# A depthwise 5x5 aggregation on TensorE: groups of four taps against groups of four and one, and rows of an accumulator laid out by partition

**Profile.** One profiled execution on the slowest core, in us unless ns is written; L12 is line 12 of the kernel. 1 busy time (PEld: TensorE's weight loads), 2 busy tenths in 40 slices (PEclk: granted clock), 3 DMA queues, 4 the chain that ended last, 5 costly groups with the idle time before them and its releaser, 6 DMA issues. The chain is left out here.

```text
span 5242.9 us, 73143 instructions
## 1 busy us (share of the span) xinstructions
PE 4334.6 (83%) x22159; PEld 1683.8 (32%) x22159; DVE 2963.4 (57%) x5294; ACT 2179.1 (42%) x4005; POOL 1825.4 (35%) x1334
## 2 busy tenths in 40 slices
PE   5499999966799999999999999967999999566323
PEld 2133333324222222222222222233444444444222
DVE  4776776656777767676767677442000000667562
ACT  3322222226356656565656566652433434413000
POOL 1000000006457777676767677870000000303001
PEclk9799999988789999999999999988999999766655
DMA  1344444436712222222222222010000000213204
GB/s 69 68 108 93 112 106 95 97 95 226 178 16 31 40 34 31 31 33 31 31 31 31 31 31 31 7 67 17 0 0 0 0 0 0 100 48 126 74 0 140
DMA packets 208261, 296.25 MB, mean 57 GB/s; under 512 B 43943, under 2 KB 136109, under 8 KB 206525
## 3 DMA queue, kind: packets, MB, share of 16 engines
q1 hardware_dynamic: 179768, 256.87, 22.1%
q10 hardware_dynamic: 23808, 25.17, 1.3%
q0 software_dynamic: 4368, 10.07, 0.6%
HBM read 94.49 MB, written 69.73 MB: 31 GB/s over the span
## 5 line engine op out<-in xcount | busy, mean ns | idle before, releaser
L1596 DVE TENSOR_REDUCE at_mx<-at_side 128x1 f32<-128x512 f32 x2048 | 1294.9, 684 | 416.3 <-PE at_side L1499 405.4
L1670 ACT ACTIVATE at_P<-at_S 128x512 f32<-128x512 f32 x2048 | 1120.3, 599 | 750.9 <-PE at_S L1531 699.8
L1429 POOL TENSOR_TENSOR at_pairs<-at_P 128x2048 f32<-128x2048 f32 x256 | 1160.7, 4534 | 318.5 <-ACT at_P L1670 298.0
L1531 PE MATMUL at_S<-at_qo,at_ko 99*128 99x512 bf16 x2048 | 785.1, 388 | 76.8 <-ACT at_P L1670 75.7
L1499 PE MATMUL at_side<-at_ko,at_qo 96*128 96x512 bf16 x2048 | 789.5, 398 | 43.5 <-DMA at_ko<-qk 22.7
L1947 ACT ACTIVATE ff_hs<-ff_ph,ff_b 128x512 f32<-128x512 f32 x512 | 351.7, 687 | 524.4 <-PE ff_ph L1917 524.4
L1542 PE MATMUL at_num<-at_P,at_rvt 128*32 128x512 f32 x4096 | 551.3, 611 | 0.0
L1917 PE MATMUL ff_ph<-ffn_Y,ff_w 128*128 (+1 forms) x1024 | 524.8, 594 | 8.6 <-DMA ff_b<-in_b_dram 8.6
L1931 PE MATMUL ff_po<-ff_hs,ff_w2s 128*128 128x512 f32 x1024 | 522.6, 592 | 0.0
L777 DVE SCALAR_TENSOR_TENSOR la_dwq<-la_pad,la_taps,la_dwq 128x1024 f32<-128x1024 f32 x384 | 491.5, 1280 | 11.0
L1966 DVE SCALAR_TENSOR_TENSOR X<-ff_po,ffn_b2w,X 128x512 f32 (+1 forms) x32 | 24.0, 751 | 822.9 <-PE ff_po L1931 822.9
(11 more groups left out here) (411 smaller groups left out, 4484.0 us busy)
## 6 DMA issues: line engine op xcount, KB each, us to landing
la_rep<-la_pad SPq DMA_DIRECT2D x512, 162.2 KB, 3.6
qk<-ap_part SPq DMA_DIRECT2D x32, 768.0 KB, 3.7
at_qo<-qk SPq DMA_DIRECT2D x192, 128.0 KB, 4.6
at_ko<-qk SPq DMA_DIRECT2D x192, 128.0 KB, 7.7
n_ln_xs<-X SPq DMA_DIRECT2D x96, 256.0 KB, 2.3
u<-ap_us SPq DMA_DIRECT2D x32, 320.0 KB, 4.0
X<-in_x_dram SPq DMA_DIRECT2D x4, 2048.0 KB, 21.0
proj<-la_y POOLq DMA_DIRECT2D x32, 256.0 KB, 4.0
```

The lines of the kernel that those rows point to most:

```text
L1429: g.tensor_tensor(pairs[i % 2][:, :, :], P[a][:, :, :], P[a + 1][:, :, :], ALU.add).then_inc(pair_done, 1)
L1531: pe.matmul(S[n % RING][:, :], ko[u][:, h, j * C:(j + 1) * C], qo[u][:, h, half * CH:(half + 1) * CH], start=True, stop=True).then_inc(s_r ...
L1596: v.reduce_max(mx[:, n // 2, n % 2:n % 2 + 1], side[bank][:, :], AX.X).then_inc(side_saved, 1)
L1670: a.activation(P[k % SLOTS][:, i, :], S[(4 * k + i) % RING][:, :], ACT.Exp).then_inc(p_ready, 1)
```

**Timings so far.**

| what | value |
|---|---|
| median of three runs | 5239.08 us (5235.24 to 5241.88) |
| the profiled execution's own time, its span | 5244.53 us, 5242.9 us |
| PE busy | 4334.6 us, 83% of the span |
| DVE busy | 2963.4 us, 57% |
| ACT busy | 2179.1 us, 42% |
| L619 (groups of four taps), PE | 480.6 us busy, 4096 records |
| `la_rep<-la_pad` | 512 DMAs of 162.2 KB, 3.6 us to landing |

**Computes.**

```python
def _aggreg(qkv, w_dw, w_pw):        # 5x5 depthwise, then a grouped 1x1 in groups of 8 channels
    y = lax.conv_general_dilated(qkv, w_dw, (1, 1), [(2, 2), (2, 2)], feature_group_count=384, ...)
    yg = y.reshape(B, 48, 8, H, W)
    return einsum('gok,bgkhw->bgohw', w_pw, yg).reshape(B, C, H, W)

qkv = einsum('oc,bchw->bohw', w_qkv, x)                     # 384 channels out of 128
qkv_ms = concatenate([qkv, _aggreg(qkv, w_dw, w_pw)], axis=1)
q, k, v1 = relu(q), relu(k), concat(v, 1)                   # 32 heads of 8
vk = einsum('bhdn,bhen->bhde', v1, k)
out = einsum('bhde,bhen->bhdn', vk, q);  out = out[:-1] / (out[-1:] + 1e-15)
out = batchnorm(einsum('oc,bchw->bohw', w_proj, out)) + x
...
# experts: 16384 tokens, 8 experts, 128 tokens (m) for each
outputs = einsum('hmei,eio->hmeo', xf[idx], experts) * gate_values
s = zeros((N, 128)).at[idx].add(outputs);  c = zeros(N).at[idx].add(1.0)
x = x + s / (c + 1.0)
```

**Patch.** Four shifted copies now hold one row of four taps (columns 0 to 3), so that five groups apply columns 0 to 3 of all five rows to one chunk. The fifth column is done in five passes of 16 matmuls of 32x32: each of the four row groups of the array works for another chunk, and each of the four column groups for other channels. PSUM has four banks for the sums, and vk, the denominator and the projection share them. A batch has 25 slots where it had 32; the steps stand at other slots, and VectorE's 25 taps are listed at five slots instead of singly. In the last layer the zeroed array's rows are ordered by partition (4 KB of memory for a partition and batch), an extra instruction works out the rows' places, and four buffers take what is read back.

```diff
-PATTERN = ((0, 0), (0, 1), (0, 3), (1, 3))
-PLACES = ((0, 1), (0, 0), (1, -1), (1, 1), (2, 0), (3, -1), (3, 1), (4, 0))
-NG = len(PLACES)
+PATTERN = ((0, 0), (0, 1), (0, 2), (0, 3))
+PLACES = tuple((y, 0) for y in range(5))
+SINGLES = tuple((y, 4) for y in range(5))
+NF = len(PLACES)
+NG = NF + len(SINGLES)
+TAP_SLOTS = 4 * NF + len(SINGLES)
+FIRST_SINGLE = 2 * NF
...
-SLOT = {0: [("tp", "agg", 0), ("tp", "agg", 1)], 2: [("tp", "agg", 2), ("tp", "agg", 3)], 5: [("vk", "agg")],
-        8: [("den",), ("tp", "base", 0), ("tp", "base", 1)], 10: [("tp", "base", 2), ("tp", "base", 3)],
-        14: [("nr", 0)], 18: [("y", 0), ("nr", 1)], 22: [("y", 1), ("tp", "base", 4), ("tp", "base", 5)],
-        26: [("vk", "base")]}
+SLOT = {0: [("tp", "agg", 0), ("tp", "agg", 1)], 2: [("tp", "agg", 2), ("tp", "agg", 3)], 4: [("vk", "agg")],
+        6: [("den",), ("tp", "base", 0), ("tp", "base", 1)], 8: [("tp", "base", 2), ("tp", "base", 3)],
+        12: [("nr", 0)], 17: [("y", 0), ("nr", 1)], 21: [("y", 1), ("tp", "base", 4), ("tp", "base", 5)],
+        23: [("vk", "base")]}
...
-EARLY = 4
-BUSY = (5, 6, 8, 9, 10, 11, 14, 15, 18, 26, 27)
-TAP_AFTER = [g for g in range(4 * NG) if g not in BUSY]
+TAPS_AT = {4: 12, 6: 1, 12: 5, 17: 6, 21: 1}
+DRAIN_AT = {FIRST_SINGLE + len(SINGLES) - 1: (0, 1), TAP_SLOTS - NF - 1: (2,), TAP_SLOTS - 1: (3,)}
...
-        acc = [m.ps(f"acc{u}", [C, CH]) for u in range(2)]
+        acc = [m.ps(f"acc{u}", [C, CH]) for u in range(4)]
...
-        vkp = m.ps("vkp", [C, CH])
-        dp = m.ps("dp", [C, CH])
+        vkp = {"agg": acc[3], "base": acc[1]}
+        dp, yp = acc[2], acc[0]
...
+                def four_taps(b, n, c, g, last):
...
                     for j in range(4):
+                        done = pe.matmul(acc[c][32 * j:32 * j + 32, :], wagg[:, p - 1, j, g, :],
+                                         view(slice(0, C), p, h, j, *PLACES[g]),
+                                         start=(c < 2 and g == 0), stop=(c >= 2 and g == NF - 1))
...
+                def one_tap(s):
+                    y, x = SINGLES[s]
+                    for c in (2, 3, 0, 1):
+                        p, h = c // 2 + 1, c % 2
+                        rows = slice(32 * c, 32 * c + 32)
+                        for j in range(4):
+                            done = pe.matmul(acc[c][32 * j:32 * j + 32, :], wagg[rows, p - 1, j, NF + s, :],
+                                             view(rows, p, h, j, y - PATTERN[c][0], x - PATTERN[c][1]),
+                                             start=(c >= 2 and s == 0), stop=(c < 2 and s == len(SINGLES) - 1))
...
                 def batch(b, u, last):
-                    for t in range(EARLY):
-                        tap(b, u, t)
+                    t = 0
                     for i, steps in slot_work(first, last):
-                        if i in TAP_AFTER:
-                            tap(b, u, EARLY + TAP_AFTER.index(i))
+                        for t in range(t, t + TAPS_AT.get(i, 0)):
+                            tap(b, u, t)
+                        t += i in TAPS_AT
...
-                    sp.dma_start(D["res"][k * 16 * C:(k + 1) * 16 * C, :].rearrange("(t p) c -> p t c", p=C),
+                    sp.dma_start(D["res"].rearrange("(p t) c -> p t c", p=C)[:, 16 * k:16 * k + 16, :],
                                  zeros[:, :, :]).then_inc(zero_out, 16)
...
+                step(v.scalar_tensor_tensor(places[:, :], tok[:, :], float(NT), tile_of[:, :], ALU.mult, ALU.add))
...
-        rows = [m.sb(f"rows{u}", [C, TI, C]) for u in range(2)]
+        rows = [m.sb(f"rows{u}", [C, TI, C]) for u in range(4)]
...
-                    wait_if(sp, x_mm, 2 * b - 2)
-                    sp.dma_start(rows[u][:, :, :], D["res"][bass.ds(b * N, N), :].rearrange("(t p) c -> p t c", p=C))\
+                    wait_if(sp, x_mm, 2 * b - 6)
+                    sp.dma_start(rows[u][:, :, :], D["res"].rearrange("(p t) c -> p t c", p=C)[:, bass.ds(b * TI, TI), :])\
                       .then_inc(rows_in[u], 16)
```

More of the change, by code:

```diff
@@ L382 @@
 SIDE = 36
-PATTERN = ((0, 0), (0, 1), (0, 3), (1, 3))
-PLACES = ((0, 1), (0, 0), (1, -1), (1, 1), (2, 0), (3, -1), (3, 1), (4, 0))
-NG = len(PLACES)
+PATTERN = ((0, 0), (0, 1), (0, 2), (0, 3))
[5 more added lines that the diff above has]
+FIRST_SINGLE = 2 * NF
 SHIFTS = tuple(SIDE * y + x for y, x in PATTERN)
 MARGIN = 1
-REP = SIDE * SIDE + 2
+REP = SIDE * SIDE + 6
 PAD = MARGIN + REP + max(SHIFTS) + 2
@@ L408, in tap_weights @@
                 out[t, :, :, :, g] = w[:, :, :, y, x].transpose(2, 0, 1)
+    for s, (y, x) in enumerate(SINGLES):
+        seen.add((y, x))
+        out[:, :, :, :, NF + s] = w[:, :, :, y, x].transpose(2, 0, 1)
     assert len(seen) == 25
@@ L443 @@
 TAPS = 25
-EARLY = 4
-BUSY = (5, 6, 8, 9, 10, 11, 14, 15, 18, 26, 27)
-TAP_AFTER = [g for g in range(4 * NG) if g not in BUSY]
-assert EARLY + len(TAP_AFTER) == TAPS
+TAPS_AT = {4: 12, 6: 1, 12: 5, 17: 6, 21: 1}
+DRAIN_AT = {FIRST_SINGLE + len(SINGLES) - 1: (0, 1), TAP_SLOTS - NF - 1: (2,), TAP_SLOTS - 1: (3,)}
+assert sum(TAPS_AT.values()) == TAPS
 def slot_work(first, last):
-    for g in range(4 * NG):
+    for g in range(TAP_SLOTS):
         yield g, [s for s in SLOT.get(g, ()) if not (last if "base" in s else first)]
@@ L603, in project, with view @@
                         p, h = divmod(c, 2)
-                        wait_if(pe, acc_saved, n + c - 1)
-                        pe.matmul(acc[h][:, :], wqkv[:, p, :], X[:, bass.ds(b * N + h * CH, CH)],
+                        wait_if(pe, acc_saved, n + c - 3)
+                        if c == 3 and isinstance(b, int) and b == 1:
+                            pe.wait_ge(vk_saved, 1)
+                        pe.matmul(acc[(c + 2) % 4][:, :], wqkv[:, p, :], X[:, bass.ds(b * N + h * CH, CH)],
                                   start=True, stop=True).then_inc(acc_ready, 1)
-                def group(b, n, i):
-                    c, g = divmod(i, NG)
+                def view(rows, p, h, j, gy, gx):
+                    at = MARGIN + (gy + 16 * h) * SIDE + gx
+                    return rep[rows, p - 1, j, at:at + 16 * SIDE].rearrange("c (y x) -> c y x", x=SIDE)[:, :, 0:HW]
@@ L611, in group @@
+                def four_taps(b, n, c, g, last):
                     p, h = c // 2 + 1, c % 2
[L612 to L616, removed]
-                    for j in range(4):
-                        view = rep[:, p - 1, j, at:at + 16 * SIDE].rearrange("c (y x) -> c y x", x=SIDE)
-                        last = pe.matmul(acc[h][32 * j:32 * j + 32, :], wagg[:, p - 1, j, g, :],
-                                         view[:, :, 0:HW], start=(g == 0), stop=(g == NG - 1))
@@ L621, in group @@
-                    if g == NG - 1:
-                        last.then_inc(acc_ready, 1)
-                def queries(b, n):
+                    if g == 0 and c < 2:
+                        if h == 0:
+                            pe.wait_ge(rep_in[1], 256 * b + 256)
+                        wait_if(pe, acc_saved, n if last else n + c - 3)
+                    if g == NF - 1 and c == 1:
+                        pe.wait_ge(rep_in[2], 256 * b + 256)
+                        wait_if(pe, acc_saved, n)
+                        if not isinstance(b, int) or b:
+                            pe.wait_ge(den_read, b)
+                            pe.wait_ge(vk_saved, vk_aggregate(b - 1, False) + 1)
@@ new lines, in four_taps @@
+                    for j in range(4):
+                        done = pe.matmul(acc[c][32 * j:32 * j + 32, :], wagg[:, p - 1, j, g, :],
+                                         view(slice(0, C), p, h, j, *PLACES[g]),
+                                         start=(c < 2 and g == 0), stop=(c >= 2 and g == NF - 1))
+                    if c >= 2 and g == NF - 1:
+                        done.then_inc(acc_ready, 1)
+                def one_tap(s):
[7 more added lines that the diff above has]
+                                             start=(c >= 2 and s == 0), stop=(c < 2 and s == len(SINGLES) - 1))
+                        if c < 2 and s == len(SINGLES) - 1:
+                            done.then_inc(acc_ready, 1)
@@ L626, in queries, with taps_at @@
+                def taps_at(b, n, i, last):
+                    if i < FIRST_SINGLE:
+                        four_taps(b, n, *divmod(i, NF), last)
+                    elif i < FIRST_SINGLE + len(SINGLES):
+                        one_tap(i - FIRST_SINGLE)
+                    else:
+                        four_taps(b, n, *divmod(i - len(SINGLES), NF), last)
+                def queries(b, n, last):
                     pe.wait_ge(tap_done, TAPS * b + TAPS)
+                    wait_if(pe, y_saved, 2 * b)
@@ L627, in queries, with work @@
                     for h in range(2):
-                        wait_if(pe, acc_saved, n + 4 + h - 1)
+                        pe.wait_ge(acc_saved, n + 1 + h)
+                        if h == 1 and not last:
```

(68 more changed lines are left out.)

**Forecast.** TensorE was taken to bound the linear attention (busy 56.3 of 60.5 us). Saving 7.2 us in 15 batches and 6 in the last (114 us), plus 10 us at the end, gave 5239 - 114 - 10 = 5115 us; range 5085 to 5185 us.

**Outcome.** The edit saved 2.4% of the run time.

| | before | after |
|---|---|---|
| median | 5240.48 us (5235.24 to 5248.93, 4 runs) | 5113.82 us (5113.56 to 5118.60, 4 runs) |
| ratio, 95% interval | | 0.9759 (0.9742 to 0.9776) |
| span of the profiled execution | 5242.9 us | 5111.9 us |
| start of the last query product, from the span's start | 1113.59 us | 999.65 us |
| from the first read of the result rows to the end | 64.9 us (5178.0 to 5242.9) | 46.6 us (5065.3 to 5111.9) |

The forecast was 5115 us. Of the 131.0 us between the two spans 113.9 us had gone by the last query product, and 18.3 us went in the last stretch; what lies between them took 1.2 us more. The spans lie further apart than the medians (131.0 for 126.7 us), because the profiled execution of the kernel before took 5244.5 us, 4 us above its median.

A forecast was written before the change was run, and what follows sets the result against it.

The forecast's parts named there:

- 7 slots of 0.87 us: Linear attention, each batch: 25 slots where there were 32, so 6.1 us leave if a pass costs as much as a group.
- 0.3 us for each of two changes of the tile shape: Linear attention, each batch: two more changes of the tile shape on TensorE, an estimated 0.3 us each.
- 0.2 us for waits on shared banks: Linear attention, each batch: an allowance of 0.2 us for new waits on shared banks.
- A pass of 16 small tiles costs as much as a group of four taps: Linear attention, fifth column of taps: a pass takes about 0.87 us, like a group, extrapolated from eight 32x32 tiles.
- passes at twice the time of a group: Linear attention: partly limited passes would give about 5185 us, the range's upper end; no chance of its own given.
- The wait of 1.9 us for VectorE's last tap goes away: Before each query product: VectorE's 40.4 us fit in the shorter batch, its taps end before TensorE's last slots, freeing 1.9 us.
- the 6 us of the forecast: Linear attention, last batch: a gain of 6 us, where each of the 15 others was to gain 7.2 us.
- Reading the result rows back at the end in longer pieces and through four buffers gives 10 us: End of the kernel: TensorE's 58.8 us wait for rows shortens, the stores remain; 10 us taken off.
- 114 us forecast: Linear attention in total: 7.2 us in each of 15 batches and 6 in the last.
- The added instruction: Last layer: the additional instruction costs 0.2 us.
- the extrapolation from eight tiles to sixteen: Linear attention: eight 32x32 tiles begin their second halves 0.46 us after the first; sixteen were assumed to run together likewise.

**Why the prediction was right, and where its terms were off.**

The change made the kernel 126.7 us faster in the medians (5240.48 to 5113.82 us, ratio 0.9759); 5115 us had been forecast. **The main cause is that TensorE, which bounds the linear attention, applies the 5x5 taps in 25 slots for a batch and not in 32.** That is worth about 5.0 us in a batch, 70 us over the 14 distances between query products that are neither the first batch nor the last. Once its wait for VectorE is gone TensorE is busy all the time: for 49.13 us of a batch of 49.13 us.

The forecast took 7 slots of 0.87 us and a wait of 1.9 us off each batch, put 0.8 us on it for changes of the tile shape and new waits, and took 10 us off the end. The total came out within 2 us; that it came so close is luck, for errors of 8 to 18 us cancelled. For a batch in which the loop doesn't turn:

| step | us | from |
|---|---|---|
| before | 56.13 | its trace |
| VectorE's taps put at five slots | -1.60 | that alone: 54.53 |
| seven groups fewer, 0.875 us each | -6.12 | how closely groups follow each other in the trace (two halves of 0.4375 us) |
| five passes at 1.10 instead of 0.875 us | +1.13 | passes issued twice |
| projections over four banks | -0.33 | two banks put back: 49.46 |
| sum | 49.21 | measured: 49.14 |

No run exchanged the groups alone; their 0.875 us rest on the trace, and on the sum that comes out within 0.1 us. The forecast's 0.3 us for each of two changes of the tile shape and its 0.2 us for waits on shared banks are shown by no run. The traces have about 0.13 us above the cadence beside a change of shape (four groups 3.63 us, where four times 0.875 are 3.50), and the four banks gave 0.33 us instead of costing any.

*A pass of 16 small tiles costs as much as a group of four taps (four tiles of 128x32).* This step missed; but passes at twice the time of a group, which had set the upper end of the range, did not come either. With each pass issued twice the batch grew by 5.50 us, so a pass takes 1.10 us where a group takes 0.875 us. Over 80 passes that is 18 us which the forecast had counted as gained. The exchange still pays: five passes (5.5 us) do what twelve of the 32 groups did (10.5 us).

The Trainium skill, on the page "TensorEngine Tiling (Array Packing)", section "Key Properties", states that tiles operate independently and can load weights and multiply in parallel. The trace agrees in kind but not to the full: a pass, four times the records of a group, takes 1.26 times as long.

*The wait of 1.9 us for VectorE's last tap goes away, since VectorE's 40 us of work fit in the shorter batch.* Right in its outcome for the batches in the middle, not in its reason: the 40 us fitted in the 56 us of the kernel before as well, and there TensorE waited. What took the wait away is where the taps stand in VectorE's list: with only these put together at five slots in the kernel before it is gone, and a batch takes 54.53 us for 56.13 us. Missed at the end: in that same kernel the last batch took 50.45 us for 46.13 us. The last batch has no projections of a next one, so TensorE comes sooner to the products whose weights (`la_dw`) VectorE makes only after 12 taps. In the changed kernel it waits 4.14 us for them, shown by its timeline of the last batch (the time in brackets is the idle time before the row):

```profile
965.36 1.97 PE L634 MATMUL la_acc<-la_rep,la_wagg 128*32 128x512 f32 x16
971.47 0.62 PE L709 MATMUL la_acc<-la_qb,la_dw 128*32 128x512 f32 x1 [4.14 <-DVE la_dw L789]
...
972.35 4.47 PE L634 MATMUL la_acc<-la_rep,la_wagg 128*32 128x512 f32 x24
...
984.53 2.85 PE L634 MATMUL la_acc<-la_rep,la_wagg 128*32 128x512 f32 x24
```

Three groups right after this wait took 4.47 us and three later ones 2.85 us; the granted clock was 0.61 over the former (972.35 to 976.76) and 1.00 over the latter. With the wait and 1.6 us at the lower clock the last batch gained 0.24 us (46.13 to 45.89 us) and not the 6 us of the forecast. Taken alone over the whole kernel, the new places of the taps gave 17 us (5224.76 for 5241.77 us).

*Not in the forecast: the turn of the loop.* The engines' programs do two batches in one pass through a loop. Five times, TensorE idles when its program jumps back, before the projections of the next batch. In the kernel before the idle time was 2.3 to 2.9 us, and in four of the five turns the granted clock fell to half (1.2 GHz of 2.4) for some of the time afterwards, while the projections ran; in the other one (at 550.11 us, after 2.76 us) it stayed at 1.00. In the changed kernel the idle time is 1.3 to 1.7 us, at a clock of 1.00. The projections after a turn, two turns before and then one after the change (timeline of TensorE):

```profile
550.11 5.61 PE L605 MATMUL la_acc<-X,la_wqkv 128*128 x12 [2.76 <-issue]
...
776.75 1.98 PE L629 MATMUL la_acc<-la_dwq,la_wpq 128*128 128x512 f32 x4 [1.86 <-DVE la_dwq L777]
781.09 7.31 PE L605 MATMUL la_acc<-X,la_wqkv 128*128 x12 [2.37 <-issue]
```

```profile
704.72 1.98 PE L669 MATMUL la_acc<-la_dwq,la_wpq 128*128 128x512 f32 x4
708.30 5.41 PE L613 MATMUL la_acc<-X,la_wqkv 128*128 x12 [1.59 <-ACT la_qa L872]
```

The granted clock of the stretch from 779 to 784 us in the kernel before (the column after POOL; DMA and GB/s follow), and of the one from 708 to 713 us after the change:

```profile
779.00:784.00 5.00, 2.91 (x4) 1.32 (x5) 4.86 (x5) 0.97 (x2) 0.00 (x0) 0.72 0.98 216
```

```profile
708.00:713.00 5.00, 4.70 (x11) 2.20 (x12) 4.86 (x5) 2.52 (x5) 0.00 (x0) 1.00 0.94 203
```

Above the plain batches the five turns cost 21.1 us before and 9.2 us after, so 12 us were gained that the forecast had not counted; they hide most of what the passes cost too much. Part of it is the clock: the turn at 1.00 cost 2.8 us in the kernel before, the other four 4.0 to 5.9 us. Three causes were tried. Moving VectorE's taps alone left the turns at 3.3 to 6.1 us each. Putting the projections back on two banks left the changed kernel's turns at 1.4 to 1.9 us. Taking half of the copies into `rep` away from the kernel before left its turns at 3.8 to 4.1 us. So none of the three is shown to be the cause.

The kept traces narrow it down. They record the DMA packets that carry instructions, too, 16 KB each. In all 40 turns of the eight profiled executions (both kernels and six variants of them) the first projection started 1.63 to 1.85 us after such a packet had landed. This packet started 1.66 to 2.28 us after the start of the query product in the kernel before, and 0.61 to 0.70 us after it in the changed one. So the trace points to a fetch of instructions at the jump back that starts about 1 us sooner. No run changed this fetch alone, and why it starts sooner stays open.

*Reading the result rows back at the end in longer pieces and through four buffers gives 10 us.* Right in its direction, too small: the last stretch fell from 64.9 to 46.6 us, and the last layer's part of the change alone gave 17 us (5224.68 for 5241.77 us). The forecast named longer pieces and four buffers in one breath; with four buffers alone the stretch took 49.0 us. So 15.9 us come from reads in flight. The trace of the kernel before pointed that way: with two buffers TensorE waited 58.8 us for rows while the DMA engines were busy for only 0.77 of the stretch (the column before the last, which is GB/s), and with four they are busy for 0.99 of it:

```profile
5178.00:5242.90 64.90, 29.75 (x128) 24.19 (x128) 21.93 (x32) 0.00 (x0) 0.00 (x0) 0.55 0.77 259
```


The sum of the linear attention, 113.9 us measured for 114 us forecast: 98.0 us from 14 distances between query products (7.0 us each, the turns' cost left out), 12.0 from the turns, 3.7 up to the first query product, 0.2 from the last batch. The term for the end was 8 us short. The added instruction was put at 0.2 us, which the forecast's sum left out, and takes 0.17 us in the trace.

**What to carry to other kernels.**

Count slots of the bounding engine, but price a new shape of instruction by a slot that is really measured: packing 16 small tiles gave 1.10 us where four long ones gave 0.875 us, and the extrapolation from eight tiles to sixteen was the largest error (18 us). When work is put together on a second engine, look also at the first and last rounds of the pipeline, where the first engine has less to do and arrives sooner (4.14 us of waiting here). Where transfers are waited for while the DMA engines are not full (0.77 here), put more of them in flight before making their pieces longer.

**What the runs showed of the hardware.**

- Sixteen 32x32 tiles over four banks of PSUM run side by side: 32 products and 32 weight loads are recorded in 1.10 us, one record each 17 ns on average. Whether a rate of issuing sets this was not tested.
- Eight tiles take 0.45 us for half of their products (683.43 to 683.88), four long ones 0.437 us, sixteen 0.55 us: the cost rose mostly between eight and sixteen. (Eight go to two banks, sixteen to four.)
- A loop's turn cost TensorE 1.4 to 6 us above a plain batch, and in 19 of 25 turns with an idle time of 2.1 to 3.4 us the granted clock fell to half for some microseconds afterwards; in 15 turns with 1.3 to 1.9 us it did not. In two turns of the kernel with only the taps moved it stayed at 1.00 after 3.2 and 3.4 us, so the length of the gap alone doesn't decide.
- At each of these 40 turns a 16 KB packet of instructions landed 1.63 to 1.85 us before TensorE's next product started.
- Reading 8 MB back in pieces of 512 bytes while storing 8 MB went at 259 GB/s, both together, with two buffers and 343 GB/s with four; 4 KB pieces with four buffers gave 360 GB/s.
